# New orders in attention, convolution, joint recall and norm, and pattern layer, with another selection of the 128 process neurons

## The diff under test

Attention (TensorE): two heads of the MLP are multiplied before the mean of the head sums, and the product for head 0 of the next pair before the MLP's last part.

```diff
+                        pe.wait_ge(s["z_out"], 8 * c + 8)
+                        mlp1(1, range(0, 2))
                         pe.wait_ge(s["zsum"], c + 1)
                         mm(bank[4][:, 0:PAIR], core.meanh, zs1[:, :], start=True, stop=True).then_inc(s["mean"], 1)
-                        mlp1(1)
+                        mlp1(1, range(2, HEADS))
...
-                        pe.wait_ge(s["xs_lo"], c + 1)
-                        for f in range(4):
-                            mlp1_end(f)
...
-                        for i in range(6):
+                        head_inputs(1 - par, 0)
+                    if e:
+                        pe.wait_ge(s["xs_lo"], c + 1)
+                        for f in range(4):
+                            mlp1_end(f)
+                    if b:
```

```diff
+def lagged(eng, last, lead, step):
+    for j in range(lead):
+        step(j, j % 2)
+    n = (NQUAD - lead) // 2
+    with eng.Fori(0, n) as t:
+        step(t * 2 + lead, lead % 2)
+        step(t * 2 + lead + 1, 1 - lead % 2)
+    for j in range(lead + 2 * n, last + 1):
+        step(j, j % 2)
...
+        centred = [sb(f"centred{i}", P, QUAD) for i in range(2)]
...
+                    if there(e):
+                        act.wait_ge(s["bounded"], e + 1)
+                        at_least(act, s["rnorm"], e)
+                        f(lnq[:, :], qss[:, :], ACT.Ln, scale=float(D * 2 ** 20)).then_inc(s["lnq"], 1)
+                        act.wait_ge(s["lnq"], e + 1)
+                        at_least(act, s["qn"], e)
+                        f(rnorm[:, :], lnq[:, :], ACT.Exp, scale=-0.5, bias=core.ln1024).then_inc(s["rnorm"], 1)
+                    if there(b):
+                        act.wait_ge(s["lnv"], b + 1)
+                        at_least(act, s["xn"], b - 1)
+                        f(rstd[1 - par][:, :], lnv[:, :], ACT.Exp, scale=-0.5).then_inc(s["rstd"], 1)
+                    if there(j):
...
+                        at_least(act, s["ssq"], j - 1)
+                        f(heads(square[par][:, :], 2), halves(CH), ACT.Square).then_inc(s["sq"], 1)
+                        at_least(act, s["xn"], j - 1)
+                        nc.scalar.copy(heads(centred[par][:, :], 2), halves(CH)).then_inc(s["xc"], 1)
...
+                        dve.wait_ge(s["rstd"], b + 1)
+                        at_least(dve, s["x"], b)
+                        tt(heads(padded[:, :], 4)[:, :, PAD:], heads(centred[par][:, :], 4), heads(rstd[par][:, :], 4), ALU.mult
+                           ).then_inc(s["xn"], 1)
+                        tap(0).then_inc(s["tap"], 1)
+                        tap(1).then_inc(s["tap"], 1)
+                    if there(e):
+                        dve.wait_ge(s["rnorm"], e + 1)
+                        tt(heads(quad(res["q"], e), 2), halves(Q[1 - par]), heads(rnorm[:, :], 2), ALU.mult
+                           ).then_inc(s["qn"], 1)
+                    if there(b):
+                        tap(2).then_inc(s["tap"], 1)
+                        tap(3).then_inc(s["x"], 1)
```

```diff
+                    b, c, d = j - 1, j - 2, j - 3
+                    if there(j):
...
+                        at_least(pe, s["lnv"], j - 3)
+                        shifted(FIRST, w(0), qd, qs).then_inc(s["hid"], 1)
+                    if there(b):
+                        pe.wait_ge(s["g"], b + 1)
+                        at_least(pe, s["o"], b)
+                        shifted(OUT, w(1), gd, gs).then_inc(s["out"], 1)
+                    if there(c):
+                        pe.wait_ge(s["stored"], c + 1)
+                        at_least(pe, s["xn"], c - 1)
+                        project(core, CH[par], core.center, half_of(hT, c)).then_inc(s["ch"], 1)
+                    if there(d):
+                        pe.wait_ge(s["sq"], d + 1)
+                        if there(j):
+                            pe.wait_ge(s["gelu"], j + 1)
+                        else:
+                            pe.wait_ge(s["lnv"], d)
+                        project(core, FIRST, core.mean, half_of(square[1 - par])).then_inc(s["ssq"], 1)
...
+                    c, d = j - 2, j - 3
+                    if there(j):
+                        nc.scalar.preload_act_table_set("gelu_and_others")
...
+                        f(heads(g[par][:, :], 2), halves(FIRST), ACT.Gelu).then_inc(s["gelu"], 1)
+                    if there(c):
+                        act.wait_ge(s["ch"], c + 1)
+                        at_least(act, s["ssq"], c - 1)
+                        f(heads(square[par][:, :], 2), halves(CH[par]), ACT.Square).then_inc(s["sq"], 1)
+                    if there(d):
+                        nc.scalar.preload_act_table_set("natural_log_exp_and_others")
+                        act.wait_ge(s["ssq"], d + 1)
+                        at_least(act, s["rstd"], d)
+                        f(heads(lnv[:, :], 2), halves(FIRST), ACT.Ln, bias=core.eps).then_inc(s["lnv"], 1)
+                        act.wait_ge(s["lnv"], d + 1)
+                        at_least(act, s["xn"], d)
+                        f(rstd[:, :], lnv[:, :], ACT.Exp, scale=-0.5).then_inc(s["rstd"], 1)
...
-        renorm(core, res)
```

```diff
-SEL_PROC = TopK(NPROC, K_PROC, 117, (0.8,), rounds=4, floor=1e-30)
+SEL_PROC = TopK(NPROC, K_PROC, 117, (0.8,), floor=1e-30)
...
+    COMBS, PROC_STEPS = 8, 40
...
+                        tt(heads(spread[odd][:, :], NT), heads(act_proc[odd][:, :], NT), over(core.ramp, NT), ALU.add
+                           ).then_inc(s["spread"], 1)
...
+                    if real(z):
+                        turn_out(0)
+                        turn_out(1)
                     if real(p):
                         turn_kept(0)
                         turn_kept(1)
+                    if real(z):
+                        turn_out(2)
...
+                    for t in range(2):
+                        if real(z):
+                            copy_out(t)
+                        if real(p):
+                            copy_kept(t)
                     if real(o):
                         act.wait_ge(s["agg"], o + 1)
                         at_least(act, s["out"], NT * o)
                         nc.scalar.copy(aggT[:, :], AGG_AT).then_inc(s["aggT"], 1)
+                    if real(z):
+                        copy_out(2)
+                    if real(j + 2):
+                        sign_in(2, j + 2, par)
+                    if real(j - 2):
+                        sign_out(2, j - 2, par)
                     if real(p):
                         active_proc(0)
...
                     if real(o):
-                        sign_out(0)
+                        sign_out(0, o, odd)
                     if real(i):
-                        sign_in(0)
-                    if real(z):
-                        copy_out(0)
-                        copy_out(1)
+                        sign_in(0, i, odd)
                     if real(o):
-                        sign_out(1)
+                        sign_out(1, o, odd)
                     if real(i):
-                        sign_in(1)
-                    if real(z):
-                        copy_out(2)
-                    if real(o):
-                        sign_out(2)
-                    if real(i):
-                        sign_in(2)
-                    if real(z):
-                        act.wait_ge(s["fin"], z + 1)
-                        at_least(act, s_dram[odd], 8 * (z - odd))
-                        nc.scalar.copy(final[odd][:, :], FINAL_AT).then_inc(s["final"], 1)
+                        sign_in(1, i, odd)
```

```diff
+                        masked_.append(chain.mark(v.scalar_tensor_tensor(
+                            out=below[t][:, 0:NPROC], in0=src(t), scalar=rung(t, 0, 1), in1=src(t),
+                            op0=ALU.is_lt, op1=ALU.mult)))
...
+                    ranked = chain.mark(v.tensor_scalar(togo[:, :], count[:, :], -1.0, float(sel.k), ALU.mult, ALU.add))
...
+                        chain.after(masked_[t])
+                        comb = below[t][:, 0:NPROC].rearrange("p (n q) -> p q n", q=COMBS)
+                        for q in range(COMBS):
+                            last = v.max(cand_proc[t][:, 8 * q:8 * q + 8], comb[:, q])
+                        combed.append(chain.mark(last))
+                    ready, from_ = combed, [cand_proc[t][:, 0:8 * COMBS] for t in range(NT)]
+                    for r in range(PROC_STEPS // 8):
...
+                            chain.after(ready[t])
+                            found.append(chain.mark(v.max(rung(t, 8 * r + 1, 8 * r + 9), from_[t])))
+                        if r < PROC_STEPS // 8 - 1:
+                            for t in range(NT):
+                                chain.after(found[t])
+                                left = left_proc[r][t][:, :]
+                                cut.append(chain.mark(v.match_replace(left, rung(t, 8 * r + 1, 8 * r + 9), from_[t], TAKEN)))
+                                from_[t] = left
+                            ready = cut
```

(108 more changed lines are left out.)

297 lines of the change are left out of this document (96 added, 201 removed).

## What the kernel has to compute

```python
h = tok(x)                              # 16x16 patches, 64 images, 144 tokens each
h = h + attn(layernorm(h))              # linear attention, 8 heads, then an MLP
h = h + experts(layernorm(h))           # 8 experts, top 2
# block 3
xc = depthwise_conv(x, 4 taps) + conv_b; q = l2norm(xc @ q_w.T)
eta, alpha = means of sigmoid(mlp(xc))
out_t = q_t + gelu(q_t @ w1_t) @ w2_t   # w1_t, w2_t: decayed and shifted with t
# block 4, for each token
input_acts = gelu(x @ input_patterns.T);  keep the 64 largest of 512
process_acts = gelu(input_repr @ process_input_weights.T)
top_p_acts, top_p_idx = top_k(process_acts, 128)      # of 256
agg_value = softmax(top_p_acts) @ process_values[top_p_idx]
output_acts = gelu(agg_value @ output_input_weights.T); keep the 64 largest of 512
out = kept output_acts @ output_patterns
```

## Baseline

| what | value |
| --- | --- |
| median of three runs | 3451.04 us |
| profiled execution, its own time | 3454.85 us |
| its span in the profile | 3452.7 us |
| busy over the span: TensorE, VectorE, ACT, GpSimd | 82%, 66%, 53%, 19% |
| 2300 to 2400 us (recall): TensorE, VectorE, ACT busy | 79.5, 71.9, 18.8 us |
| 2400 to 2500 us (renorm): TensorE, VectorE, ACT busy | 59.1, 11.5, 30.7 us; granted clock 0.52 and 0.53 |
| 2850 to 3300 us (pattern layer): VectorE, ACT busy | 424 us (94%), 364 us (81%) |
| one load of ACT's tables | 1.28 us |

### One profiled run, no edit

One profiled execution on the slowest core, in us unless ns is written; L12 is line 12 of the kernel. 1 busy time (PEld: TensorE's weight loads), 2 busy tenths in 40 slices (PEclk: granted clock), 3 DMA queues, 4 the chain that ended last, 5 costly groups with the idle time before them and its releaser, 6 DMA issues. The chain is left out here.

```text
span 3452.7 us, 53842 instructions
## 1 busy us (share of the span) xinstructions
PE 2819.4 (82%) x15668; PEld 2375.0 (69%) x15668; DVE 2290.2 (66%) x7351; ACT 1831.4 (53%) x3923; POOL 649.5 (19%) x912
## 2 busy tenths in 40 slices
PE   8799999999999997999999996688555746676737
PEld 6478888888888886999999994365333535554535
DVE  4366666666666645666666665546178979999987
ACT  1255555555555544444444444442368757878745
POOL 0033343433333330000000000050011111211110
PEclk9899999999999998999999998898577868888868
DMA  8332323222222310000000000000000000000000
GB/s 312 102 80 59 75 57 74 62 69 68 63 74 58 76 32 38 1 0 0 0 0 0 0 0 6 0 0 0 14 1 3 6 5 5 8 5 7 5 5 12
DMA packets 99375, 119.53 MB, mean 35 GB/s; under 512 B 18409, under 2 KB 93425, under 8 KB 98866
## 3 DMA queue, kind: packets, MB, share of 16 engines
q1 hardware_dynamic: 98818, 117.36, 12.3%
q10 hardware_dynamic: 432, 0.85, 0.1%
HBM read 37.93 MB, written 4.72 MB: 12 GB/s over the span
## 5 line engine op out<-in xcount | busy, mean ns | idle before, releaser
L1005 ACT ACTIVATE moe_gel<-banks,moe_up_b 128x384 f32<-128x384 f32 x384 | 220.5, 581 | 365.7 <-PE banks L924 365.4
L1061 DVE SCALAR_TENSOR_TENSOR moe_hid<-banks,moe_up_b,moe_gel 128x384 f32<-128x384 f32 x384 | 235.0, 617 | 211.0 <-ACT moe_gel L1005 211.0
L547 PE MATMUL banks<-att_u_hi,att_m_lo 128*128 128x288 f32 x1024 | 320.9, 313 | 0.0
L548 PE MATMUL banks<-att_u_hi,att_m_hi 128*128 128x288 f32 x1024 | 303.0, 296 | 0.0
L549 PE MATMUL banks<-att_u_lo,att_m_hi 128*128 128x288 f32 x1024 | 302.6, 295 | 0.0
L932 PE MATMUL banks<-moe_w_down,moe_hid 128*128 128x128 f32 x2304 | 290.2, 276 | 1.2
L932 PEld LDWEIGHTS banks<-moe_w_down,moe_hid 128*128 128x128 f32 x2304 | 282.4, 191 | 5.7 <-issue 5.0
L922 PE MATMUL banks<-moe_x_hi,moe_w_lo 128*128 128x384 f32 x768 | 280.8, 366 | 4.3 <-POOL moe_x_lo L905 2.8
L924 PE MATMUL banks<-moe_x_hi,moe_w_hi 128*128 128x384 f32 x768 | 258.5, 337 | 0.0
L923 PE MATMUL banks<-moe_x_lo,moe_w_hi 128*128 128x384 f32 x768 | 258.2, 336 | 0.0
L496 POOL TENSOR_TENSOR att_zs<-att_z 128x576 f32<-128x576 f32 x128 | 201.3, 1593 | 199.0 <-ACT att_z L705 130.5
(11 more groups left out here) (346 smaller groups left out, 7531.1 us busy)
## 6 DMA issues: line engine op xcount, KB each, us to landing
x<-in_x SPq DMA_DIRECT2D x32, 858.0 KB, 4.6
att_kk<-att_k_hi SPq DMA_DIRECT2D x256, 72.0 KB, 2.1
att_kk<-att_k_lo SPq DMA_DIRECT2D x256, 72.0 KB, 2.1
att_qq<-att_q_hi SPq DMA_DIRECT2D x256, 72.0 KB, 2.1
att_qq<-att_q_lo SPq DMA_DIRECT2D x256, 72.0 KB, 2.1
out_tokens<-pat_final SPq DMA_DIRECT2D x24, 192.0 KB, 2.1
fold_w<-in_att_w SPq DMA_DIRECT2D x1, 2048.0 KB, 17.1
moe_w_up<-in_moe_up SPq DMA_DIRECT2D x1, 2048.0 KB
```

What stands on the lines that cost most here:

```text
L547: mm(out, w["m_lo"][:, m], u_hi[:, of_head(h)], start=h == 0, stop=False)
L548: mm(out, w["m_hi"][:, m], u_hi[:, of_head(h)], start=False, stop=False)
L1005: f(gel[c][:, :], bank[2 * c][:, 0:CHUNK], ACT.Gelu_apprx_sigmoid, bias=up_b[:, 4 * e + c:4 * e + c + 1]).then_inc(s["gelu"], 1)
L1061: v.scalar_tensor_tensor(out=hid[e % 2][:, c * CHUNK:(c + 1) * CHUNK], in0=bank[2 * c + 1][:, 0:CHUNK], scalar=up_b1[:, m:m + 1], in1=gel[ ...
```

## Measured

The edit saved 7.2% of the run time.

The changed kernel took 3201.59 us (median of four runs, 3201.02 to 3205.7), where the kernel before took 3450.83 us beside it. The ratio is 0.9279, with a 95% interval of 0.9263 to 0.9296: 249 us less, within the forecast range of 3125 to 3260 us.

A forecast was written before the change was run, and what follows sets the result against it. Four stages had different limits: TensorE in attention, VectorE's waits in convolution and renorm, VectorE's pace in the pattern layer. Gains 50 + 25 + 80 + 110 = 265 us gave 3186 us, range 3125 to 3260.

The forecast's parts named there:

- Attention, forecast 50 us: Attention: TensorE nearly always busy, waits 39.1 us for low halves and 25.8 us for head sums; 50 of 65 us gained.
- Convolution, forecast 25 us: Convolution: VectorE's waits on ACT's rstd (23.5 us) and rnorm (26.1 us) mostly hidden by splitting over more steps; 25 us gained.
- Recall and norm, forecast 80 us: Recall and renorm joined: 16 quads at about 6.3 us plus 15 us fill, about 115 us against some 200.
- Pattern layer, forecast 110 us: Pattern layer, paced by VectorE: 85 us from waits, loop turns and selection, plus 25 us for the fallbacks.
- 25 us for the fallbacks: Pattern layer: two tiles sorted in full, some 22 us each; 40 steps in place of 32 may spare one or both.
- thirteen: Pattern layer, slower case: new check of the combs sends thirteen tiles to the fallback at 22 us, eating the gain; chance 0.03.
- the third counts: Pattern layer: VectorE's wait of 22.8 us for these counts would go.
- the transposes of the kept outputs 24.3 us: Pattern layer: VectorE's wait of 24.3 us for the transposes back would go.
- the rival that I named: Pattern layer, follow-up with third counts late: ACT 5.5 us later, windows 1 us or more longer, 3225 us and more.
- the new selection costs VectorE about as much as the old: Pattern layer: no saving on VectorE from the new selection itself, while GpSimd gets one more addition.
- The turns of the loop: Pattern layer: unrolling VectorE's windows takes away the loop's turns, most of 24.1 us.

## Review

### Why the prediction was right

**The main cause.** Of the 249 us, 139.5 were gained in the pattern layer, in two parts. One is the fallback: two tiles sorted in full on VectorE, which paces that layer, cost 63.0 us (the kernel before with the flag never raised took 3388.97 us beside 3451.97), and after the change no tile is sorted in full. The other is the window, 35.35 us before and 31.8 us after: VectorE's own work in it fell from 33.2 to 31.6 us, and its idle time, most of it at the turns of its loop, from 2.1 to 0.2 us. With the loop put back alone the kernel took 3227.38 us, 25.8 us more than the changed kernel's 3201.59, and with the old selection put back alone 3227.53 us, 25.9 us more.

Neither counts without the new orders: with TensorE's and ACT's old orders, but with the new selection and the written-out windows, the kernel took 3278.86 us, 77.3 us more than the changed kernel. That is all that was left beside the fallback and the other stages (249.2 - 63.0 - 110.0 = 76.2 us), so on the old orders the shorter work of VectorE brought next to nothing. Its steady windows took 34.9 us there, 3.1 us more than in the changed kernel: 1.8 us of waiting for the transposes of the kept outputs, 0.2 us for the flags, and 1.1 us more of VectorE's own time. Most of that 1.1 us is its masking of the outputs, which took 1075 ns an operation in place of 747, mostly where it overlapped GpSimd's new addition; no run separated this from the rest. The remaining 110.0 us came from attention (49.5), recall and norm (36.3) and the convolution (24.2).

**Attention, forecast 50 us, measured 49.5.** TensorE set the pace there, and two waits of it, 64.9 us together, fell to 5.6 us when products that were ready were put ahead of them. I took off 15 us for what would come in their place, and the wait for the masked scores grew from 4.9 to 19.8 us, just that. By these waits alone the gain would be 44.4 us (59.3 - 14.9). TensorE's own busy time up to the first product of the experts also fell, from 1186.3 to 1179.1 us, which I had not counted and without which 50 us would have been too much. All this was read from the two traces; no run undid it alone.

**Convolution, forecast 25 us, measured 24.2.** The size was right and the way only half. I said that the waits for rstd and rnorm would mostly go. The one for rstd did in the steady quads, 11.3 us in total, but 12.2 of its 23.5 us had stood before the first quad, and 12.6 us still do. That for rnorm stayed (26.1 to 25.2 us), and the wait for the sums (9.2 to 0.2 us), which I had not named, made up for it. Together these waits fell by 20.8 us of the 24.2. So the forecast hit its size partly by luck. No run undid this change alone either.

**Recall and norm, forecast 80 us, measured 36.3: the term that was wrong.** Two numbers failed. I took the two stages before as some 200 us, from two stretches of 100 us, but they took 178.4. And I took 6.3 us a quad from each engine's own work, with the two table loads counted in ACT's sum, and no chain through the engines. In the joined stage TensorE alone was busy for 6.7 us a quad (106.6 / 16), more than that. The timeline of ACT and TensorE in the loop of the changed kernel shows the chain (start, length, what, idle before):

```profile
2298.79 1.28 ACT L1515 ACT_TABLE_LOAD   x1
...
2303.35 0.65 ACT L1522 ACTIVATE recall_square<-banks 128x576 f32<-128x576 f32 x1 [2.26 <-PE banks L1182]
...
2304.01 1.28 ACT L1524 ACT_TABLE_LOAD   x1
...
2305.31 0.74 ACT L1527 ACTIVATE recall_lnv<-banks,const 128x576 f32<-128x576 f32 x1
2306.08 0.68 ACT L1530 ACTIVATE recall_rstd<-recall_lnv 128x576 f32<-128x576 f32 x1
...
2306.20 0.72 PE L1479 MATMUL banks<-recall_q_decay,mem_w 128*128 128x288 f32 x2 [1.99 <-ACT recall_lnv L1527]
...
2306.78 1.28 ACT L1515 ACT_TABLE_LOAD   x1
```

The hidden layer and the norm's sums share one pair of banks. TensorE may write the next hidden layer only when ACT has read the sums (1.99 us of waiting). ACT reads them only after the square and a table load, and the square waits 2.26 us for a product that stands behind the hidden layer and the output in TensorE's queue. One turn is 7.99 us (2298.79 to 2306.78). Of the two loads only the second is on this chain. With both left out (and a square in place of the recall's Gelu, so that one table serves all) a turn took 6.9 to 7.0 us in place of 8.0: one load of 1.28 us less, and 0.2 to 0.3 us in which ACT then waited for the sums, which the load had hidden. The stage took 122.7 us in place of 142.1, though ACT's own work fell by 40 us (84.6 to 44.9). TensorE's granted clock in the stage was 0.97 in place of 0.92, so not all of the 19.4 us need be the load. The Trainium skill (page "ScalarE: Activation LUTs", section "What ACT_TABLE_LOAD costs") gives a load as about 1283 ns and a drain of about 1380 ns with every switch. The load agrees (1283 ns in the groups). The drain isn't seen here: the logarithm starts 0.02 us after the load ends and the load 0.01 us after the square, and the turn fell by less than one load.

The joining brought one more thing that I had not counted. In the norm before the change TensorE ran at a granted clock of 0.53, and in the joined stage at 0.92; one product with the centring matrix took 663 ns there on average and takes 408 ns now. Its busy time over the two stages fell from 130.5 to 106.6 us for the same 384 instructions. How much of the 36.3 us this is wasn't measured.

**Pattern layer, forecast 110 us, measured 139.5: right in sign, by sums that don't carry.** Four steps of it:

- I wrote 25 us for the fallbacks, of 22 us each. They cost 63.0 us together and were both gone. I had counted the rounds and not the 8.3 us that passed before the window could close. At 31.5 us a tile, some eight tiles sent to the fallback, and not thirteen, would have eaten the gain (an estimate, 249 / 31.5).
- I gave the third counts (ACT's last sign pass over the input and output activations) 22.8 us and the transposes of the kept outputs 24.3 us, as waits of every window that would go. In fact 19.7 of the 22.8 us were one wait while the pipeline filled, and a wait of 17.1 us for the threshold stood there after the change. Of the 24.3 us, 12.2 were one wait too, and in the steady windows neither wait occurred. A total over 24 windows doesn't say that a steady window has it; the number of times and the longest do.
- Yet the place of the third counts matters more than anything else in this layer: with them alone at the end of ACT's window the kernel took 3316.96 us, 115.4 us more. It isn't because VectorE waits for them: no wait for these counts stands in that trace from 2500 to 3100 us. By the two traces, at the head of the window they fill the time in which ACT waits for TensorE's products on the selected inputs (2.2 us a window in place of 6.4). At the end they hold up all that ACT owes TensorE in the next window. I did not see this in the prediction, and not before that run either, when I expected some 13 us at most (the rival that I named was 23 us and more).
- I said that the new selection costs VectorE about as much as the old. It costs it 1.3 us a window less (33.1 against 31.8 us), 25.9 us as a whole. The turns of the loop, most of 24.1 us in the forecast, were worth 25.8 us.

So the errors partly cancelled: 44 us too much for recall and norm, 29.5 us too little for the pattern layer. That the sum came within 16 us (265 forecast, 249 measured) is in part luck.

**What stays open.** The new orders were not run with the loop and the old selection together, so what they are worth on those isn't known. Which part of the 77.3 us is the transposes' place and which the copies' wasn't separated either. That the third counts alone cost more (115.4 us) than all the old orders together (77.3 us) fits with the old orders having the copies of the outputs in that place, but no run shows it. The gains of attention, the convolution and the joined stage are differences of stage lengths between two traces; none of the three changes was run alone.

### What to carry to other kernels

Before a wait is taken as a gain, ask in which windows it stands: its count and longest piece tell filling a pipeline from a loss of every turn. When several queues run close to one pace, the gain of shortening one engine shows only once the others' orders allow it, so try such changes together and undo them one by one. Work on old data that nobody waits for belongs where its engine would wait, not at the end of its turn. A rare slow path on the pacing engine is worth its own run with the flag held down, and a run that changes values has to be checked for having set it off.

### What the hardware showed that I had not expected

A turn of the loop on VectorE left it idle 2.9 to 3.7 us in the kernel before (24.1 us at 7 turns) and 2.5 to 2.8 us with the loop put back into the changed kernel. A return from the full sort left it idle 8.3 to 8.4 us in the kernel before; in the run without the table loads, where one tile was sorted in written-out windows, 4.7 us passed before the sort and 3.1 us behind it. The Trainium skill (page "Advanced Engine Details and Errata", section "Control Flow Timing") gives a branch as some 51 ns, and 108 ns with a comparison. So by these figures the branch itself isn't what was paid for here. The same page of the Trainium skill (section "ISA Cache") has two lines of 256 instructions, which would make a jump back over some hundreds of instructions a new fetch. No run here shows that cause, but the traces have packets on instruction queues, and some fall into these gaps. In the kernel before, one landed in each of the two gaps behind a sort, here the second (3355 to 3364 us: packets, MB, share of the 16 engines):

```profile
q14 instruction: 1, 0.01, 0.3%
```

Two landed in each of the six gaps of 3.4 to 3.7 us at the turns, and one in that of 2.9 us. In the changed kernel with the loop put back, it was one in six of the seven gaps and two in the other. The rows don't tell for which engine they were, and none landed in the gaps of 4.7 and 3.1 us around the sort in the written-out windows, so the cause stays open.

An operation on 128x256 with a tensor and a tensor took VectorE 417 ns (median) with the scalar as a constant and 478 to 480 ns in the new selection, where the scalar is read per partition. The element count is the same, and other differences between the two (the tensors and comparisons) were not separated.

With the old orders of TensorE and ACT put back, GpSimd's addition on 128x768 (1.83 us) often ran beside VectorE's three operations on 128x512 that mask the outputs. These then took 3.3 to 3.7 us together in place of 2.07. Of two that could be read alone, one started 0.14 us and one 0.43 us behind the addition, and both ended 0.55 us behind its end. VectorE's operation was held up in whole rather than slowed a little, as far as these rows show it.
